# Paged attention on one core: the loop over tiles written out, and VectorE's addition of a finished tile's result moved to the head of the next tile's first unit

### What does this kernel compute?

```python
x = x + conditional_mix(x, w0[cond])          # step 0
x = x + linear(x) + 2.0 * top2_lora(x)        # step 1
x = x + conditional_mix(x, w2[cond])          # step 2
q, k, v = x @ Wq.T, x @ Wk.T, x @ Wv.T        # step 3
q, k = rope(rmsnorm(q, qw), pos), rope(rmsnorm(k, kw), pos)
kc, vc = k_cache[block_table], v_cache[block_table]          # 16 pages of 32 keys
k_all, v_all = concat(kc, k), concat(vc, v)                  # 544 keys
scores = where(valid, q @ k_all.T * SCALE, -1e30)
o = softmax(scores) @ v_all
x = x + o.reshape(64, 32, 4096) @ Wo.T
```

### What was edited?

Tiles 2 to 15 are written out as straight code on all five engines, so that no engine jumps back and tile numbers are constants. On VectorE `result(t - 2)` comes ahead of the first unit's mask and maximum, where it came behind that unit's last operation.

```diff
             body(0, 0, 0)
             body(1, 1, 1)
-            with engine.Fori(2, NT - 1, 2) as t:
-                body(t, 0, 2)
-                body(t + 1, 1, 2)
+            for t in range(2, NT):
+                body(t, t % 2, 2)
...
-            with pool.Fori(2, NT - 3, 2) as t:
-                body(t, 0, 2)
-                body(t + 1, 1, 2)
-
-            body(NT - 2, 0, 2)
-            body(NT - 1, 1, 2)
+            for t in range(2, NT):
+                body(t, t % 2, 2)
...
                 for i in range(U):
                     n = t * U + i
+                    if i == 0 and past == 2:
+                        result(t - 2, p)
                     maximum(t, i)
...
                     if past or i >= 2:
                         low(n - 2, i % 2)
-                    if i == 0 and past == 2:
-                        result(t - 2, p)
```

### Where does the old version spend its time?

How to read it: one execution, slowest core, us unless ns; L and a number is a source line. 1 busy time by engine, 2 the same in 40 slices (tenths; PEclk the granted TensorE clock), 3 DMA queues, 4 the chain that set the end, 5 groups by cost and what they waited for, 6 DMA issues and landing times.

```text
span 2377.8 us, 62324 instructions
## 1 busy us (share of the span) xinstructions
PE 2124.6 (89%) x17328; PEld 1356.7 (57%) x17328; DVE 1706.7 (72%) x4445; ACT 1489.5 (63%) x4201; POOL 1072.9 (45%) x1841
## 2 busy tenths in 40 slices
PE   0886989989899995799998999998998999998999
PEld 0443444444444443567776776766776776776775
DVE  7786676767767674677776776776776776776774
ACT  0443666666666664667776776765775776776774
POOL 3342444444444443455444544544444544544542
PEclk9998999999999997999999999999998999999999
DMA  7884454555545448988887887876887887887882
GB/s 277 315 290 171 138 190 143 166 174 164 194 150 178 161 160 281 313 250 248 250 246 223 250 243 229 248 236 210 247 248 212 247 246 219 246 247 213 250 251 70
DMA packets 402162, 522.83 MB, mean 220 GB/s; under 512 B 50865, under 2 KB 297521, under 8 KB 399794
## 3 DMA queue, kind: packets, MB, share of 16 engines
q1 hardware_dynamic: 361010, 371.71, 50.2%
q0 software_dynamic: 40832, 147.34, 19.0%
HBM read 426.36 MB, written 92.54 MB: 218 GB/s over the span
## 4 chain that ended last, share of the span: by engine, by line
PE 52%; issue 4%; SPq 2%; DVE 2%; DMA 1%; POOL 0%; ACT 0%; DVEq 0%; POOLq 0%
PE att_y L1515 13%; PE att_scores L1469 13%; PE att_tr L1478 9%; PE att_o L1503 4%; PE att_o L1504 4%; PE att_o L1505 4%; SPq L95 1%; PE att_tr_new L1484 1%; PE att_o L1506 1%; PE att_scores L1470 1%; SPq L101 1%; DVE att_prob L1614 1%; DVE att_res L1643 0%; DMA att_values<-v_parts,att_idx 0%; DVE att_tpl L1638 0%
## 5 line engine op out<-in xcount | busy, mean ns | idle before, releaser
L1614 DVE CUSTOM_DVE_ANT_0 att_prob<-att_scores,att_mask 128x544 f32<-128x544 f32 x512 | 370.8, 724 | 337.0 <-PE att_scores L1470 263.8
L1546 ACT ACTIVATE att_tph<-att_tr 128x512 f16<-128x512 f32 x512 | 306.5, 599 | 374.7 <-PE att_tr L1478 372.9
L1415 POOL CAST att_parts<-wh 128x96 f16<-128x96 f32 x512 | 136.2, 266 | 623.4 <-DVE wh L1631 420.4
L1515 PE MATMUL att_y<-att_wo,att_ot 128*128 128x512 f16 x1536 | 409.7, 381 | 7.6 <-DVE att_res L1643 7.6
L1638 DVE TENSOR_TENSOR att_tpl<-att_tr,att_tph 128x512 f16<-128x512 f32 x512 | 349.6, 683 | 0.7 <-ACT att_tph L1546 0.5
L1478 PE MATMUL att_tr<-ident,wh 128*128 128x128 f32 x2048 | 331.9, 286 | 0.0
L1087 POOL TENSOR_TENSOR proj_rn<-proj_ra,proj_rb 128x512 f32<-128x512 f32 x128 | 162.6, 1271 | 322.3 <-DVE proj_rb L1212 322.3
L963 PE MATMUL proj_blk<-wh,proj_xt 128*128 128x512 f16 x768 | 296.0, 385 | 0.8 <-DVE proj_xt L1168 0.8
L965 PE MATMUL proj_blk<-wh,proj_xt 128*128 128x512 f16 x768 | 295.4, 385 | 0.0
L964 PE MATMUL proj_blk<-wl,proj_xt 128*128 128x512 f16 x768 | 295.4, 385 | 0.0
L1469 PE MATMUL att_scores<-wh 128*128 128x512 f16 x768 | 230.2, 390 | 63.4 <-issue 27.0
(11 more groups left out here) (195 smaller groups left out, 5235.5 us busy)
## 6 DMA issues: line engine op xcount, KB each, us to landing
wh<-k_parts SPq DMA_DIRECT2D x512, 128.0 KB
att_keys<-k_parts SPq DMA_DIRECT2D x512, 128.0 KB
q_parts<-proj_turned SPq DMA_DIRECT2D x128, 256.0 KB, 2.9
v_new_parts<-proj_vp SPq DMA_DIRECT2D x64, 256.0 KB, 3.0
wh<-q_parts SPq DMA_DIRECT2D x32, 512.0 KB
att_query<-q_parts SPq DMA_DIRECT2D x32, 512.0 KB
pro_ring<-in_w_t SPq DMA_DIRECT2D x12, 1024.0 KB
mix_wraw<-in_w_t POOLq DMA_DIRECT2D x24, 512.0 KB, 5.9
```

The source lines that it names most:

```text
L1515: last = mm(y_ps[:, :], ot[p][:, a, h, :], wo[:, h, w, :], start=(h == 0 and start), stop=(h == HQ - 1 and stop))
L1546: copy = lambda out, in_, **kw: nc.scalar.activation(out, in_, ACT.Copy, **kw)
L1614: v.tensor_tensor_reduce(out=prob[q][:, :], in0=sc[q], in1=mask[bi % 2][:, at:at + LK], scale=1.0, scalar=-3.0e38, op0=ALU.add, op1=ALU.ma ...
```

### What were the times without the change?

| what | before |
|---|---|
| median of 3 runs | 2382.95 us (2371.11 to 2383.89) |
| profiled execution, its own time | 2379.47 us |
| span of that execution | 2377.8 us |
| granted TensorE clock, mean | 0.968 |
| PE busy | 2124.6 us (89%) |
| DVE busy | 1706.7 us (72%) |
| ACT busy | 1489.5 us (63%) |
| POOL busy | 1072.9 us (45%) |
| DMA, mean of the span | 220 GB/s |
| additions of a result on VectorE, first and last | 1107.5 and 2374.5 us, 16 of about 0.74 us |

### What was predicted before the run?

TensorE was taken to bound the attention phase, so only its standing still could go. Jumps (42 to 49 us) and the addition (7 to 9) gave 49 to 58; 2382.95 less 54 is 2329 us, 2314 to 2347 8 times in 10.

### Faster or slower?

Run time went down by 2.6%.

| what | before | after |
|---|---|---|
| median (4 runs each, side by side) | 2380.63 us (2371.11 to 2383.89) | 2313.6 us (2313.32 to 2314.93) |
| ratio, 95% interval | | 0.9741 [0.9712, 0.977] |
| profiled execution, its own time | 2379.47 us | 2313.32 us |
| span of that execution | 2377.8 us | 2311.5 us |
| granted TensorE clock, mean | 0.968 | 0.981 |

The changed kernel is faster, by 67.0 us between the medians and by 2.6% by the ratio. The two profiled executions split that: the attention phase, where the change acts, is 59.6 us shorter. The 6.7 us ahead of it lie in stages whose code is the same. In the eight profiled executions of this study that phase starts anywhere from 919.6 to 928.1 us, so those 6.7 us are not put down to the change.

A forecast was written before the change was run, and what follows sets the result against it.

The forecast's parts named there:

- TensorE sets the pace, so only its standing still can go: Attention phase, tile without a jump: TensorE busy 84.23 of 84.91 us at clock 1.00, other engines 18 us or more to spare.
- The six jumps give 42 to 49 us: Attention loop: each of six tiles beginning with a jump back takes 7.1 to 8.2 us more; straight code saves 42 to 49.
- The rest of a jump's excess follows from TensorE's stop of 3.82 us; VectorE comes late to its maximum: At a jump: beyond TensorE's 3.82 us stop, the excess is VectorE's late maximum and a clock of 0.96 to 0.98.
- The moved addition fits into VectorE's idle time at the tile head and gives 7 to 9 us: Tile head: the addition, about 0.74 us, fits VectorE's 0.84 us idle; TensorE's unit 1 wait goes, 7 to 9 us saved.
- Transfers might not keep the faster pace: Attention tiles: transfers, code included, lag; TensorE waits about 8 us in each of 14 tiles, giving 2441 us; slower 0.03.
- The sum, 2329 us with a range of 2314 to 2347: Whole kernel: jumps and addition save 49 to 58 us together; 2382.95 less 54 is 2329, range 8 times in 10.

### Why was the prediction right in direction, and which term was mis-sized?

The main cause of the measured outcome is the end of the jumps back. With straight code alone, and the addition at its old place, the kernel took 2320.57 us (ratio 0.9759 [0.9714, 0.9803]). Over the twelve tiles in which the six jumps lay, it saved 55.9 us out of 60.4 for the whole change. At each jump the engines stopped until the code at the loop's head was there, and VectorE's two stops in series set the price.

- *TensorE sets the pace, so only its standing still can go.* This held for tiles without a jump: TensorE is busy for 84.2 us before and after, and the tile fell to 84.43 us at a granted clock of 1.00. Where a tile began with a jump, the busy time fell too, from 86.1 to 86.9 us: of the 55.9 us that straight code saved, 37.2 were TensorE's standing still and 18.6 its busy time at the higher clock.
- *The six jumps give 42 to 49 us.* That the jumps give the gain held, and the term was too small: 55.9 us, 9.3 for each jump. The bounds were read from two jump tiles, at 91.98 and 93.12 us, against one tile of 84.91. The six stand between 92 and 97 us, and four of the six tiles behind them took 85.8 to 86.9 us, also longer than 84.9. The largest excess, 12 us, and the tiles behind were left out of the bounds.
- *The rest of a jump's excess follows from TensorE's stop of 3.82 us; VectorE comes late to its maximum.* This step failed. With TensorE alone in the loop a jump costs 4.4 us; with VectorE alone in the loop it costs 9.4 us, and the kernel is back at 2375.56 us. VectorE stops twice in series, about 4.2 us each at one jump of the kernel before, and TensorE's stop hides behind that.
- *The moved addition fits into VectorE's idle time at the tile head and gives 7 to 9 us.* The direction held and the size was too large: between straight code alone and the whole change a tile falls from 84.80 to 84.43 us, 4.5 us over the twelve tiles and about 5 over 14. The median falls by 7.0 us and the attention phase by 7.3, but 2.7 of the latter lie in the first two tiles, whose code is the same. It doesn't fit whole, since mask and maximum come later and TensorE waits 0.53 us at the head shown, and it paid measurably only in straight code: with the loop kept the move measured a ratio of 0.999 [0.9968, 1.0013].
- *Transfers might not keep the faster pace.* They did: from 1080 us on no wait of TensorE for a transfer is left in the list, at a steady 250 GB/s, and the wait for free buffers of the queue that loads the keys grew from 238.3 to 253.7 us.
- *The sum, 2329 us with a range of 2314 to 2347.* The median is 2313.6, 0.4 us below the range; the ratio applied to the 2382.95 us that the prediction started from gives 2321 us (2314 to 2328). The forecast saving of 54 us compares with 59.6 in the attention phase; that it came so near is in part luck, as the jumps gave 7 to 14 us more than forecast and the addition 2 to 4 us less. Another 6.7 us between the profiled executions lie in the stages ahead of it, whose code is unchanged and whose end moved by up to 8.5 us between kernels; where those come from stays open.

That the stops are code being read is shown, for one of VectorE's two, by the place of the code: with VectorE alone in the loop, and 64 tiny memsets ahead of it (1.84 us in all) that push the loop's code on, one of two stops vanished, the instruction queue read 146 packets in place of 152, and the kernel went from 2375.56 to 2344.32 us. The Trainium skill, "Runtime: NRT & Kernel Launch", section "Instruction fetch mechanics", says that each engine reads its code ahead in sequence, in blocks, and that a taken branch to code outside the blocks it holds has to wait for a transfer. The traces agree: from 1080 us on the changed kernel shows no stop without a releaser over 0.2 us ahead of TensorE's scores, and the jumps show 2.7 to 6.1 us there. The same section of the Trainium skill says that the block boundaries of straight code are mostly hidden. The trace of the changed kernel agrees, by the same 0.2 us. That a head just ahead of a block's end needs two reads in series fits the two stops, the shift and the one packet fewer for each jump; the block's end itself is seen in no trace. What share of the stop that stayed is reading and what share is other work of the jump was not measured.

### What carries over to other kernels?

Look at what the engines do at a loop's jump: idle time with no releaser, once per pass and on several engines at once, is the price of the jump, here 9.3 us for a pass of 179 us, and the engine with the longest series of stops sets it. Straight code takes it away, and more tiles to a pass lower it (with two jumps the twelve tiles took 22 us more than in the changed kernel, with six 57 to 58). Where a loop has to stay, try moving its code by some instructions: here 64 of them took VectorE's jump from 9.4 to 5.6 us. A small reordering on the engine that is late at the jump brought nothing that could be measured while the jump was there, and 0.37 us a tile once it was gone.

### What did the runs show of the hardware?

- One jump of VectorE cost 9.4 us or 5.6 us with the same loop, by where its code lay (twelve tiles in 1071.6 and 1048.7 us against 1014.9 without a jump).
- Code is read over two queues, in packets of 16.4 KB (2.31 MB in 141) and 8.2 KB (1.47 MB in 179) on average. The looped kernel read 3.78 MB and the straight one 3.12 MB. With only TensorE in the loop the first queue alone read more than with straight code (141 packets against 125), with only VectorE in it the second alone (152 against 131).
- After TensorE stood still at a jump of the kernel before, its clock was granted at 0.95 to 0.98 over the tile and its first scores took 0.60 us each instead of 0.38. With TensorE alone in the loop, the first scores took 0.39 us behind stops of 2.97 and 3.42 us, and 0.60 us behind stops of 2.84 and 3.06 us.
